# The ends of a blocked graph layer on one core: who makes the low half of h, who adds x, and in what order the first couple of pairs runs

**Trace summary.** How to read it: one execution, slowest core, us unless ns; L and a number is a source line. 1 busy time by engine, 2 the same in 40 slices (tenths; PEclk the granted TensorE clock), 3 DMA queues, 4 the chain that set the end, 5 groups by cost and what they waited for, 6 DMA issues and landing times.

```text
span 835.2 us, 14779 instructions
## 1 busy us (share of the span) xinstructions
PE 794.1 (95%) x5271; PEld 468.3 (56%) x5274; DVE 687.6 (82%) x1225; ACT 657.3 (79%) x1174; POOL 145.8 (17%) x241
## 2 busy tenths in 40 slices
PE   2999999989998999999999999999999999999994
PEld 1444474635454666666666666666666666666652
DVE  6999877995577888888888888888888887979762
ACT  3999659975777888888888888888888888888840
POOL 3777561002201001000000000101010010101011
PEclk9999999999999999999999999999999999999998
DMA  8999930054546456566565656656575757574446
GB/s 348 420 420 422 426 130 2 1 202 102 152 127 169 134 177 126 178 127 182 122 189 136 180 143 161 152 151 157 148 173 151 171 146 180 138 180 78 100 84 119
DMA packets 38328, 144.15 MB, mean 173 GB/s; under 512 B 3944, under 2 KB 4080, under 8 KB 37232
## 3 DMA queue, kind: packets, MB, share of 16 engines
q1 hardware_dynamic: 28752, 109.66, 35.6%
q0 software_dynamic: 9360, 33.56, 24.1%
q10 hardware_dynamic: 144, 0.00, 0.0%
HBM read 76.09 MB, written 67.11 MB: 171 GB/s over the span
## 4 chain that ended last, share of the span: by engine, by line
PE 67%; DVE 13%; issue 9%; DMA 4%; POOL 3%; ACT 2%; SPq 0%; POOLq 0%; ACTq 0%; DVEq 0%
PE ps L1845 43%; PE ps L1878 8%; PE ps L1912 7%; DVE halves L1089 4%; DVE halves L1081 4%; DMA out_dram<-result 3%; PE ps L1819 3%; PE ps L1818 3%; PE ps L1820 3%; POOL noise L624 2%; DMA x_most<-in_x_dram 1%; ACT h L756 1%; POOL h_lo L636 1%; DVE mean_var L1091 1%; ACT adj_t L872 0%
## 5 line engine op out<-in xcount | busy, mean ns | idle before, releaser
L1845 PE MATMUL ps<-right,left 128*128 128x512 f16 x2016 | 458.0, 380 | 8.2 <-DVE result L1483 3.1
L1845 PEld LDWEIGHTS ps<-right,left 128*128 128x128 f16 x2016 | 195.8, 98 | 224.2 <-DVE result L1483 4.3
L958 ACT ACTIVATE z<-ps,dinv_y 128x128 f32<-128x128 f32 x472 | 128.5, 384 | 42.5 <-PE ps L1820 42.4
L817 ACT CAST left<-z 128x512 f16<-128x512 f32 x189 | 111.8, 625 | 37.7 <-DVE z L1300 27.5
L1324 DVE TENSOR_TENSOR left<-z,left 128x512 f16<-128x512 f32 x189 | 125.8, 683 | 0.7 <-ACT left L817 0.7
L664 POOL DMA_DIRECT2D out_dram<-result x31 | 27.4, 885 | 341.2 <-DVE result L1483 330.3
L1818 PE MATMUL ps<-w_hi,h_hi 128*128 128x128 f16 x496 | 86.3, 219 | 0.0
L1819 PE MATMUL ps<-w_lo,h_hi 128*128 128x128 f16 x496 | 86.3, 219 | 0.0
L1820 PE MATMUL ps<-w_hi,h_lo 128*128 128x128 f16 x496 | 86.3, 219 | 0.0
L1692 PE MATMUL ps<-x_most,ident 128*128 128x512 f32 x166 | 74.0, 606 | 12.5 <-ACT x_most L717 12.5
L756 ACT ACTIVATE h<-x,norms 128x1024 f32<-128x1024 f32 x62 | 77.2, 1246 | 6.4 <-POOL h_lo L636 6.4
(11 more groups left out here) (218 smaller groups left out, 1156.5 us busy)
## 6 DMA issues: line engine op xcount, KB each, us to landing
x<-in_x_dram SPq DMA_DIRECT2D x64, 512.0 KB, 5.2
out_dram<-x SPq DMA_DIRECT2D x64, 512.0 KB, 4.6
out_dram<-result POOLq DMA_DIRECT2D x63, 512.0 KB, 6.9
x_most<-in_x_dram SPq DMA_DIRECT2D x27, 1024.0 KB, 17.9
x_most<-in_L_gnn_gumbel_dram SPq DMA_DIRECT2D x8, 1024.0 KB, 20.9
x_end<-in_x_dram SPq DMA_DIRECT2D x4, 1024.0 KB, 19.0
x_most<-in_x_dram SPq DMA_DIRECT2D x2, 256.0 KB, 2.9
x_most<-in_x_dram SPq DMA_DIRECT2D x1, 512.0 KB, 6.0
```

Source lines behind the costliest of these rows:

```text
L817: act.copy(left[:, left_slot(p, k), k, 0], z[:, place_in_z(p, of)]).then_inc(left_hi_ready, 1)
L958: mul = act.activation(z[:, of, c % KS * P:c % KS * P + P], y_bank(b)[:, c * P:c * P + P], ACT.Copy, scale=dinv_y[:, c:c + 1])
L1845: mm = pe.matmul(bank(BANK[k]), left[:, left_slot(p, k), k, left_part, i * P:i * P + P], right[:, right_half, i, RIGHT[k]], start=(k in OP ...
```

**Old kernel.**

| | before |
|---|---|
| time, median of 3 (range) | 836.31 us (835.24 to 837.86) |
| the profiled execution, its time and span | 837.02 us, 835.2 us |
| busy: PE, DVE, ACT, POOL | 794.1, 687.6, 657.3, 145.8 us |
| PE busy in 200 to 230 us | 28.56 of 30 us |
| PE busy in 230 to 244, 244 to 267, 267 to 290 us | 13.04 of 14, 20.44 of 23, 22.32 of 23 us |
| PE busy in 320 to 780 us | 460.00 of 460 us |
| PE busy in 797.5 to 805 us | 6.53 of 7.5 us |
| last matmul ends, last scale on DVE starts, last transfer is issued | 824.37, 824.37, 825.61 us |

**Computes.**

```python
h = maximum(layernorm(x, axis=-1), 0)
xp = transpose(h, (2, 0, 1))                  # nodes, batch, time
# adjacency from the similarity of the batch mean plus gumbel noise
adj = (score0 > score1)
adj_sym = clip(adj + adj.T, 0, 1)
nmask = clip(adj_sym + eye, 0, 1)
common = nmask @ nmask.T
W = adj * where(adj_sym * (common > 1) > 0, common / common.max() * common, 0)
dinv = where(W.sum(0) > 0, W.sum(0) ** -0.5, 0)
Wn = dinv[:, None] * W * dinv[None, :]
xw = einsum('nbt,to->nbo', xp, weight)        # weight is adj, 128 x 128
out = einsum('sd,sbt->dbt', Wn, xw) + bias
return x + transpose(out, (1, 2, 0))
```

**Patch.**

- GpSimd no longer makes `h_lo` of batches 4, 5 and 6; VectorE makes them, with `low_h` calls in the first two pairs. GpSimd still makes those of batches 2 and 3.
- In the odd pair of the first couple, TensorE does P3 after Q4 and Q3 where it did it before them, and VectorE does `scale_c11(p - 1)` after the low halves of P1 and P2 of the next pair where it did it before.
- For batches 60 to 63, ScalarE no longer adds the bias and SyncE no longer stores x. VectorE adds bias and x to `result` in one operation, and SyncE stores the sum plainly. Pair 30's first result goes to a buffer of `x2`. For the very last product, TensorE does the left and the right 256 columns one after the other, in two banks, and VectorE scales, adds and hands on each of them by itself.

```diff
...
@@ -282,6 +283,10 @@
         def first_slot(p):
             return p % 2
+
+        def first_tile(p):
+
+            return x2[0] if p == LAST_COUPLE else result[:, first_slot(p)]
         TURN_SLOT = (2, 3, 2, 3, 1, 2, 3, 1)
         def turns_kept(t):
...
@@ -553,12 +560,25 @@
             sp.wait_ge(z_second_ready, S)
             load(7, 7)
             store_x(0)
-            for b in range(1, B):
+            for b in range(1, 2 * LAST_COUPLE):
                 store_x(b)
                 next_load(b - 1)
-            for slot in range(2):
-                sp.wait_ge(result_stored[slot], 16 * (PAIRS // 2))
-            sp.wait_ge(result_stored[2], 16 * (PAIRS + 1))
+
+            def store_result(n, b, cols, from_):
+
+                sp.wait_ge(result_ready, n)
+                sp.dma_start(out_btn[:, b, cols], from_).then_inc(last_stored, 16)
+
+            p = LAST_COUPLE
+            every = slice(0, N)
+            store_result(1, 2 * p + 1, every, result[:, 2])
+            store_result(2, 2 * p, every, first_tile(p)[:])
+            store_result(3, 2 * p + 2, every, first_tile(p + 1)[:])
+            for n, cols in enumerate((slice(H, N), *ACROSS)):
+                store_result(4 + n, 2 * p + 3, cols, result[:, 2, cols])
+            for slot in range(3):
+                sp.wait_ge(result_stored[slot], 16 * (LAST_COUPLE if slot == 2 else LAST_COUPLE // 2))
+            sp.wait_ge(last_stored, 16 * 6)
         @block.gpsimd
         def _(pool):
@@ -664,23 +684,11 @@
                 pool.dma_start(out_btn[:, ds(2 * p + 1, 1), :], result[:, 2:3],
                                accum_op=ALU.add).then_inc(result_stored[2], 16)
-            def add_second_half(p, cols, ready):
-
-                wait_stored(2 * p + 1)
-                pool.wait_ge(ready, p + 1)
-                pool.dma_start(out_btn[:, 2 * p + 1, cols], result[:, 2, cols],
-                               accum_op=ALU.add).then_inc(result_stored[2], 16)
-
-            low_h(4, 0)
-            for p in range(FIRST_COUPLED):
-                if p:
-                    for b in (5, 6):
-                        pool.wait_ge(y_done, b)
-                        low_h(b, b % 2)
-                add_first(p)
-                add_second(p)
-            for p in range(FIRST_COUPLED, PAIRS - 1):
-                if odd_of_couple(p):
+            for p in range(LAST_COUPLE + 1):
+                if p < FIRST_COUPLED:
+                    add_first(p)
+                    add_second(p)
+                elif odd_of_couple(p):
                     if not deep(p):
                         add_first(p - 1)
                     add_second(p)
@@ -689,15 +697,10 @@
                 else:
                     if deep(p - 2):
                         add_first(p - 2)
-                        if not deep(p):
-                            add_first(p - 1)
-                    add_second(p)
-                    if deep(p - 2) and deep(p):
+                    if p < LAST_COUPLE:
+                        add_second(p)
+                    if deep(p - 2):
                         add_first(p - 1)
-            add_first(PAIRS - 2)
-            add_second_half(PAIRS - 1, slice(H, N), c22_ready)
-            add_first(PAIRS - 1)
-            add_second_half(PAIRS - 1, slice(0, H), c21_ready)
         @block.scalar
         def _(act):
@@ -966,7 +969,8 @@
             def plain_pair(p):
                 keep_u1(p)
-                add_bias(2 * p + 1)
+                if p < LAST_COUPLE:
+                    add_bias(2 * p + 1)
                 high_fixed(2 * p + 3)
                 keep_u2(p)
                 if p >= FIRST_COUPLED:
...
@@ -1474,38 +1479,55 @@
                     dve.wait_ge(c21_ready, p)
                 dve.tensor_tensor(bank(BANK_E), u2[:], bank(BANK_D), ALU.add).then_inc(e_seeded, 1)
-            def half(slot, m):
-                return result[:, slot, m * H:m * H + H]
-
-            def scale_c(p, k, which, slot, m, ready):
+            def half(p, e, m):
+                return (result[:, 2] if e else first_tile(p))[:, m * H:m * H + H]
+
+            def scale_c(p, k, which, e, m, ready):
                 dve.wait_ge(product_done, done_count(p, k))
-                dve.tensor_tensor(half(slot, m), bank(which), dinv_row[:, m * H:m * H + H], ALU.mult).then_inc(ready, 1)
+                dve.tensor_tensor(half(p, e, m), bank(which), dinv_row[:, m * H:m * H + H], ALU.mult).then_inc(ready, 1)
             def scale_c11(p):
                 dve.wait_ge(q_done, q_count(p, Q4 if odd_of_couple(p) else Q3))
                 first_free(p)
-                dve.tensor_tensor(half(first_slot(p), 0), c11_bank(p), dinv_row[:, 0:H], ALU.mult).then_inc(c11_ready, 1)
+                dve.tensor_tensor(half(p, 0, 0), c11_bank(p), dinv_row[:, 0:H], ALU.mult).then_inc(c11_ready, 1)
             def scale_c12(p):
                 dve.wait_ge(r_done, r_count(p, R4 if odd_of_couple(p) else R2))
                 first_free(p)
-                dve.tensor_tensor(half(first_slot(p), 1), c11_bank(p), dinv_row[:, H:N], ALU.mult).then_inc(c12_ready, 1)
+                dve.tensor_tensor(half(p, 0, 1), c11_bank(p), dinv_row[:, H:N], ALU.mult).then_inc(c12_ready, 1)
             def first_free(p):
-                if p >= 2:
+                if p == LAST_COUPLE:
+                    dve.wait_ge(x2_in[0], stored_x(2 * p - 4))
+                elif p >= 2:
                     dve.wait_ge(result_stored[first_slot(p)], 16 * (p // 2))
             def sum_c22(p):
                 dve.wait_ge(u4_ready, p + 1)
-                if p:
+                if p > LAST_COUPLE:
+                    dve.wait_ge(last_stored, 16)
+                elif p:
                     dve.wait_ge(result_stored[2], p * 16)
-                dve.tensor_tensor(half(2, 1), u4_of(p)[:], bank(BANK_D), ALU.add).then_inc(c22_summed, 1)
+                dve.tensor_tensor(half(p, 1, 1), u4_of(p)[:], bank(BANK_D), ALU.add).then_inc(c22_summed, 1)
                 dve.wait_ge(c22_summed, p + 1)
-                dve.tensor_tensor(half(2, 1), half(2, 1), dinv_row[:, H:N], ALU.mult).then_inc(c22_ready, 1)
-
+                dve.tensor_tensor(half(p, 1, 1), half(p, 1, 1), dinv_row[:, H:N], ALU.mult).then_inc(c22_ready, 1)
+
+            def add_x(e, p, cols, ready, count):
+
+                dve.wait_ge(ready, count)
+                if not e:
+                    dve.wait_ge(c12_ready, p + 1)
+                elif cols.stop == N:
+                    dve.wait_ge(c22_ready, p + 1)
+                tile = result[:, 2] if e else first_tile(p)
+                dve.scalar_tensor_tensor(out=tile[:, cols], in0=tile[:, cols], scalar=bias_sb[:, 0:1],
+                                         in1=x2[(2 * p + e) % XB][:, cols], op0=ALU.add,
+                                         op1=ALU.add).then_inc(result_ready, 1)
+
+            every = slice(0, N)
             parts(S - 2, 0)
             parts(S - 2, 1)
             low_left(0, P1)
@@ -1544,32 +1566,35 @@
                 add_left(1, S4)
                 low_left(1, P7)
                 low_left(1, P6)
-                scale_c(0, P4, BANK_E, 2, 0, c21_ready)
+                scale_c(0, P4, BANK_E, 1, 0, c21_ready)
                 low_left(1, P5)
                 low_left(1, P3)
                 low_left(1, P4)
+                low_h(4)
             def single_pair(p):
+                low_h(2 * p + 3)
                 seed_e(p)
                 scale_even(2 * p + 2)
                 low_left(p + 1, P1)
-                scale_c(p, P2, BANK_B, first_slot(p), 0, c11_ready)
+                scale_c(p, P2, BANK_B, 0, 0, c11_ready)
                 low_left(p + 1, P2)
                 sum_c22(p)
                 sum_right_quarters(QT3)
                 sum_right_quarters(QT1)
                 add_left(p + 1, S3)
                 add_left(p + 1, S1)
-                scale_c(p, P3, BANK_A, first_slot(p), 1, c12_ready)
+                scale_c(p, P3, BANK_A, 0, 1, c12_ready)
                 add_left(p + 1, S2)
                 add_left(p + 1, S4)
                 low_left(p + 1, P7)
                 low_left(p + 1, P6)
-                scale_c(p, P4, BANK_E, 2, 0, c21_ready)
+                scale_c(p, P4, BANK_E, 1, 0, c21_ready)
                 low_left(p + 1, P5)
                 low_left(p + 1, P3)
                 low_left(p + 1, P4)
+                low_h(2 * p + 4)
                 sum_right_quarters(QT2)
                 sum_right_quarters(QT4)
...
@@ -1614,6 +1639,9 @@
                 else:
                     low_left(p + 1, P3)
                 low_left(p + 1, P4)
+                if p == LAST_COUPLE:
+                    dve.wait_ge(bias_in, 16)
+                    add_x(1, p, every, c21_ready, p + 1)
                 if p == FIRST_COUPLED:
                     low_h(2 * p + 4)
                     sum_right_quarters_r(QT3)
@@ -1628,7 +1656,8 @@
                 seed_e(p)
                 add_q5(p)
                 sum_c22(p)
-                scale_c11(p - 1)
```

(50 more changed lines are left out.)

**Predicted.** With TensorE busy without a gap from 290 us, only the two ends of the pair loop could gain. 836.3 - 6.4 (early end) - 1.0 (pair 30's wait) - 2.9 (last store) = 826.0 us, range 822 to 831.

**Outcome.** Run time went down by 1.9%.

The change takes the kernel from 836.71 us (median of 6, 835.24 to 837.86) to 821.22 us (median of 6, 820.43 to 821.58). The ratio is 0.9813, with a 95% interval of 0.9801 to 0.9826.

What follows compares the result with a forecast made beforehand.

Steps and rivals of the forecast that it cites:

- 6.4 at the early end: Early pair loop: sum of gap and slow stretch 2.1 + 1.7, order in pair 3 2.2, other waits 0.4.
- 1.0 in pair 30: At 804 us: the wait of 1.0 us goes, as pair 30's result has its own buffer.
- 2.9 behind the last matmul: Kernel's end: a plain 128 KB store lands at 829.6, where the last accumulating transfer landed at 832.5; 2.9 us won.
- a middle without a gap on TensorE: From 290 us, for 460 us and longer: TensorE is busy without a gap, so the middle cannot shrink.
- The early stores are held up behind h_lo of batch 6: Pair 1: GpSimd's accumulating stores wait behind h_lo, started at 213.15; with GpSimd only issuing, they start at 208 to 211.
- TensorE's gap of 2.1 us in pair 2: After pair 1's late store, landing at 228.98: TensorE's idle 2.08 us goes, counted as 2.1.
- the 1.7 us by which the twelve matmuls behind it were slow: TensorE's next twelve matmuls after the gap: 4.44 us returns to 2.75, as the granted clock no longer drops; 1.7 us.
- Other waits around 200 to 215: Early end, around 200 to 215 us: other waits go, worth 0.4 us.
- The order in pair 3, with half of the waits for ScalarE behind it: Pairs 3 and 4: TensorE's 1.80 us wait goes, perhaps with half of 1.4 us of ScalarE waits; counted as 2.2.
- VectorE would end 2.5 us after TensorE: Kernel's end: with extra additions ahead of the last quarter, VectorE ends near 826.9 us on the old clock.
- the plain store landed in 1.7, not 2.7: Last store: a plain one of 128 KB behind three others was to land about 2.7 us later, at 829.6.

**Why the prediction was wrong.**

The forecast was 826.0 us, as 836.3 - 6.4 at the early end - 1.0 in pair 30 - 2.9 behind the last matmul. The direction and the two ends were right, and so was a middle without a gap on TensorE. The sum, 10.3 us, was 5.2 short of the 15.5 measured. The measured gain has two main causes of like size.

- **Main cause at the early end, 6.0 of the 15.5 us.** The accumulating stores of pair 1, which free a place that VectorE needs, stood behind a subtraction in GpSimd's queue, and ScalarE added a bias late, which bunched two stores and two loads of x beside them and stood ahead of copies that TensorE waits for. With both put back in the changed kernel it took 828.27 us, 6.0 more; with only GpSimd's subtractions put back ahead of its stores 1.7 more (823.48 us); with only the bias late 1.1 more by the trace (823.27 us). Either relief alone nearly suffices, so neither is worth its own share of the total. How much of the late bias is crowding, and how much its place ahead of the copies, was not told apart.
- **Main cause at the late end, 5.85 us behind the last matmul.** The last results no longer go out by accumulating transfers of GpSimd: VectorE adds x, and SyncE stores the sum plainly. With GpSimd issuing these last stores as plain ones, and nothing else altered, the kernel took 824.90 us, 3.1 more than with SyncE; 2.5 of them by the traces stand between the last landing and the end of the span (3.0 us against 0.5). The last transfer landed 6.7 us after its issue when it accumulated (256 KB), 2.1 as a plain one from GpSimd and 1.7 from SyncE (128 KB each). In that comparison accumulating, size and the transfers still in flight beside it change together, and they were not told apart for the very last transfer; plain stores of 256 and 512 KB from GpSimd at the same end took at most 3.0 us, so size explains little.

The rest is the order in pair 3 (1.7 by the trace when it alone is put back) and the wait in pair 30 (1.3).

The steps of the forecast, one by one:

- *The early stores are held up behind h_lo of batch 6.* Right, and shown: with GpSimd still subtracting but behind the stores, the kernel took 821.54 us, the same as with VectorE doing it. But it was given the whole gap. The step that failed is that it counted two early edits (who makes h_lo, and the order in pair 3) where there were three, and passed over the moved bias addition: in the plain pairs ScalarE now adds the bias of batch 2p+2 ahead of the casts for the next pair, where it did so after them and after h of batch 2p+4. The 12.5 us that the transfer had needed to land was a sign that its late issue was not the whole story.
- *TensorE's gap of 2.1 us in pair 2 goes, and the 1.7 us by which the twelve matmuls behind it were slow (4.44 us for 2.75).* Both went, 3.9 us of lead. The reason given for the second was wrong: the granted clock did fall after the gap (0.88 over 230 to 244 us before), but with GpSimd's work and the bias both put back TensorE had a gap of 1.19 us and kept its full clock, and still reached the same place 9.18 us later, against 9.17 with the slow matmuls. The chain that starts at VectorE's late sum and ends in ScalarE's copy set the time. That the term came out was luck.
- *Other waits around 200 to 215: 0.4.* Mis-sized: 1.6 us of lead stood there. 0.88 was a wait for ScalarE's copy behind the late bias addition. That wait is gone when either the bias or GpSimd's work is moved; but with only GpSimd's subtractions put back, TensorE waited 0.86 us for the next copy, and ScalarE 1.36 us for GpSimd ahead of it.
- *The order in pair 3, with half of the waits for ScalarE behind it: 2.2.* These terms, 1.80 and half of 1.4, add up to 2.5. It was 2.7 (the lead goes from 5.86 us at P6 of pair 3 to 8.61 at the end of pair 29). The old order alone costs 1.7 by the trace, with its 1.80 us wait; a wait of 0.77 behind it comes with the late bias alone.
- *The wait in pair 30: 1.0.* It was 1.3. With only the early parts of the change in the kernel before, TensorE still waited 0.76 us there.
- *Behind the last matmul: 2.9 won.* It was 5.85, the largest miss and the second step that failed. The end before was set at the landing of the last transfer, at 832.5, though the span was known to end at 835.2, and the stretch behind the landing was taken as the same in both kernels: 2.9 us stand between the landing of GpSimd's last transfer and the end, and 0.5 after SyncE's. The forecast that VectorE would end 2.5 us after TensorE was near (2.8), and the plain store landed in 1.7, not 2.7.

The Trainium skill's page "DMA: Bandwidth & Descriptors", in its section "SWDGE vs HWDGE vs iDMA", says that only GpSimd can issue an accumulating transfer and sends plain ones to SyncE or ScalarE. The runs bear out the second half: the same plain stores were 3.1 us dearer from GpSimd.

**What to carry to other kernels.**

An engine that issues transfers is a queue: arithmetic in front of an issue delays the place that the transfer frees, and putting it behind the issue can be as good as giving it to another engine. At the end of a kernel, account for the span up to its very end and not to the last landing, and look at what can replace an accumulating transfer by an addition on an engine and a plain store, even if that engine then finishes later. When a transfer on the path lands much later than its kind does elsewhere, look for who else moves data at that moment, and for what set the time of that.

**What the runs showed of the hardware.**

- After the last landing the span went on for 2.9 to 3.2 us in the three kernels whose last transfer GpSimd issued (plain or accumulating) and 0.5 us where SyncE did. What runs in that time no trace here shows.
- GpSimd's issue of a plain store took 0.54 us, of an accumulating one mostly 0.87, SyncE's 0.33.
- Two accumulating stores of 512 KB, issued 0.6 us apart, landed 10.5 us after their issue (median) beside two stores and two loads of x, and 8.8 us where the first store and load of x went some 8 us earlier; where the two were also issued 3.1 us apart, it was 6.7 us.
- Beside GpSimd's subtraction of 2.66 us (from 213.15) a VectorE operation of two SBUF inputs that started at 213.86 took 2.50 us; the same took 0.69 after the change, without the neighbour. The Trainium skill's page "SBUF — State Buffer", section "SBUF: two separate sides", says that VectorE, with two SBUF inputs, and GpSimd, when it reads SBUF, share a pair of ports as an exclusive lock. The trace agrees, with VectorE's end at 216.36 behind GpSimd's at 215.81. It had no effect on the time that shows: GpSimd doing that work behind the stores gave 821.54 us, with VectorE's 2.50 us still there.
